# Splitting the subtraction of a high part over three engines in a grouped attention

**Profile.** One profiled execution on the slowest core, in us unless ns is written; L12 is line 12 of the kernel. 1 busy time (PEld: TensorE's weight loads), 2 busy tenths in 40 slices (PEclk: granted clock), 3 DMA queues, 4 the chain that ended last, 5 costly groups with the idle time before them and its releaser, 6 DMA issues.

```text
span 1154.6 us, 18380 instructions
## 1 busy us (share of the span) xinstructions
PE 1075.7 (93%) x6720; PEld 733.1 (63%) x6720; DVE 667.5 (58%) x1413; ACT 587.0 (51%) x1186; POOL 177.9 (15%) x515
## 2 busy tenths in 40 slices
PE   1899999999999999999999998968888699999998
PEld 1566666676666666666766656644454478888887
DVE  5656665656656566666556647556665465444443
ACT  0456666656666556666566643146766332222222
POOL 4321211112111112111111100024222000000000
PEclk9999999999999999999999997579999699999999
DMA  6000000000000000000000002000000000000001
GB/s 151 1 1 1 1 1 1 2 1 1 1 1 1 1 1 1 1 1 2 1 1 1 1 1 63 1 0 1 1 1 1 1 1 20 19 19 19 19 20 37
DMA packets 22752, 11.49 MB, mean 10 GB/s; under 512 B 7841, under 2 KB 22289, under 8 KB 22673
## 3 DMA queue, kind: packets, MB, share of 16 engines
q1 hardware_dynamic: 19553, 8.86, 3.0%
q10 hardware_dynamic: 3120, 1.57, 0.5%
HBM read 9.38 MB, written 1.05 MB: 9 GB/s over the span
## 4 chain that ended last, share of the span: by engine, by line
PE 86%; DVE 7%; ACT 4%; issue 2%; DMA 1%; POOL 0%; SPq 0%; ACTq 0%; DVEq 0%
PE ps L512 16%; PE ps L473 12%; PE ps L486 11%; PE ps L784 7%; PE ps L494 4%; PE ps L776 4%; PE ps L778 4%; PE ps L777 4%; PE ps L415 3%; PE ps L416 2%; PE ps L417 2%; PE ps L452 2%; ACT pT L928 2%; ACT pT L913 1%; PE ps L675 1%
## 5 line engine op out<-in xcount | busy, mean ns | idle before, releaser
L1137 DVE TENSOR_REDUCE nmax<-ps 128x1 f32<-128x666 f32 x256 | 206.0, 846 | 95.1 <-PE ps L473 95.1
L841 ACT ACTIVATE prob<-ps,nmax 128x666 f32<-128x666 f32 x256 | 207.4, 820 | 11.5 <-DVE nmax L1137 11.5
L512 PE MATMUL ps<-pT,v 128*64 128x512 f32 x768 | 192.4, 609 | 0.7 <-DVE big L1156 0.7
L486 PEld LDWEIGHTS ps<-consts,prob 128*128 128x128 f32 x1024 | 110.6, 142 | 107.5 <-ACT prob L841 67.3
L1150 DVE COPY pT<-ps 128x512 f32<-128x512 f32 x128 | 88.5, 692 | 149.9 <-PE ps L486 149.9
L473 PE MATMUL ps<-qk 64*128 64x334 f32 x1536 | 155.9, 334 | 1.2 <-issue 0.8
L857 ACT COPY pT<-ps 128x512 f32<-128x512 f32 x128 | 75.0, 586 | 155.7 <-PE ps L496 155.7
L486 PE MATMUL ps<-consts,prob 128*128 128x128 f32 x1024 | 141.9, 281 | 4.5 <-DVE v L1124 4.3
L473 PEld LDWEIGHTS ps<-qk 64*128 64x128 f32 x1536 | 119.7, 189 | 36.5 <-issue 27.0
L1443 POOL COPY prob_tail<-prob 128x26 f32<-128x26 f32 x256 | 53.1, 207 | 402.0 <-ACT prob L841 402.0
L1001 ACT ACTIVATE pT<-ps 128x512 f32<-128x512 f32 x64 | 38.3, 598 | 132.3 <-PE ps L778 125.8
(11 more groups left out here) (199 smaller groups left out, 1558.7 us busy)
## 6 DMA issues: line engine op xcount, KB each, us to landing
v<-in_L_ffn_w_dram SPq DMA_DIRECT2D x8, 176.0 KB, 2.3
v<-in_L_ffn_v_dram SPq DMA_DIRECT2D x8, 176.0 KB, 2.3
big<-in_L_xattn_Wkv_dram ACTq DMA_DIRECT2D x2, 512.0 KB, 9.3
v<-in_L_ffn_w_dram SPq DMA_DIRECT2D x16, 64.0 KB, 2.2
out_dram<-big SPq DMA_DIRECT2D x4, 256.0 KB, 2.3
x<-in_x_dram SPq DMA_DIRECT2D x1, 768.0 KB, 9.8
big<-in_L_xattn_Wq_dram ACTq DMA_DIRECT2D x1, 512.0 KB, 5.7
wo<-in_L_xattn_Wo_dram SPq DMA_DIRECT2D x1, 512.0 KB
```

The lines of the kernel that those rows point to most:

```text
L486: last = tr(ps[:, T0 + h, k * P:(k + 1) * P], prob[:, t % 3, h, k * P:(k + 1) * P], ident)
L512: last = mm(ps[DH0 * h:DH0 * h + DH0, PVB, :], v0[:, u // VP % 2, k, P * (u % VP) + DH0 * h:P * (u % VP) + DH0 * h + DH0], pT[:, u % 2, i, ...
L841: af(prob[:, t % 3, h, :].rearrange("p (c k) -> p c k", c=2), scores_view(h), ACT.Exp, bias=nmax[:, t % 3, h:h + 1], accum_out=den[:, t % ...
L1137: rd(nmax[:, t % 3, h:h + 1], scores_view(h), AX.XY, ALU.max, negate=True).then_inc(s["m_done"], 1)
```

**Starting point.**

- time, median of three: 1153.68 us
- profiled execution, own time: 1156.39 us
- its span: 1154.6 us
- PE / DVE / ACT / POOL busy: 1075.7 / 667.5 / 587.0 / 177.9 us
- granted TensorE clock, 742 to 760, 760 to 780, from 780 us on: 0.59, 0.78, 1.00
- one unit of the second attention, 793.51 to 801.50 us: 7.99 us

**Task.**

```python
x = x + xattn0(ctx, layernorm(x))                 # 16 heads of 64
x = x + routed_adapters(layernorm(x))
# the second attention, where the change is: x (4, 512, 128), ctx (4, 154, 128), 16 heads of 8
Q = split_heads(layernorm(x) @ Wq + bq)
K = split_heads(ctx @ Wk + bk)
V = split_heads(ctx @ Wv + bv)
scores = einsum('bhqd,bhkd->bhqk', Q, K) / sqrt(8)
scores = where(mask == 0, -1e9, scores)
out = einsum('bhqk,bhkd->bhqd', softmax(scores), V)
x = x + out @ Wo + bo
x = x + routed_ffn(layernorm(x))                  # 8 experts, width 352
```

**Patch.** ScalarE makes only the rounded copy. GpSimd multiplies it by the mask into a new tile `q_minus` (or `k_minus`), which takes the room of `q_full` (or `k_full`). VectorE adds the bias and `q_minus` to the projection that it reads from PSUM. The waits follow: TensorE holds the PSUM bank until VectorE has read it, where it was ScalarE before. The other edits are the new semaphores and the names of the two tiles.

```diff
@@ TensorE
             def q1_proj(y):
                 if y == 1:
-                    pe.wait_ge(s["q1_split"], 2)
+                    pe.wait_ge(s["q1_slots"], 1)
             def kv1_proj(y):
                 if y > 0:
-                    pe.wait_ge(s["k1_split"], 2 * y)
+                    pe.wait_ge(s["k1_slots"], y)
             def rows1(z):
                 if z + 1 < UNITS1:
-                    pe.wait_ge(s["q1_split"], 2 * (z + 2))
+                    pe.wait_ge(s["q1_slots"], z + 2)
                 if now and extra_of(u) is not None:
                     if next_one:
-                        pe.wait_ge(s["k1_split"], 2 * y + 2)
+                        pe.wait_ge(s["k1_slots"], y + 1)
@@ ScalarE
             def q1_split(y):
                 act.wait_ge(s["q1_proj"], y + 1)
                 if y > 0:
-                    act.wait_ge(s["q1_slots"], y)
-                for o in (q_full, q_high.bitcast(F32R)):
-                    af(o, ps[:, QB, :], ACT.Identity, bias=b_slots[:, 0, y % GH:y % GH + 1]).then_inc(s["q1_split"], 1)
+                    act.wait_ge(s["q1_minus"], y)
+                af(q_high.bitcast(F32R), ps[:, QB, :], ACT.Identity, bias=b_slots[:, 0, y % GH:y % GH + 1]).then_inc(s["q1_split"], 1)
             def k1_split(y):
                 act.wait_ge(s["kv1_proj"], y + 1)
                 if y > 0:
-                    act.wait_ge(s["k1_slots"], y)
-                for o in (k_full, k_high.bitcast(F32R)):
-                    af(o, ps[:, KB, 0:C], ACT.Identity, bias=b_slots[:, 1, y % GH:y % GH + 1]).then_inc(s["k1_split"], 1)
+                    act.wait_ge(s["k1_minus"], y)
+                af(k_high.bitcast(F32R), ps[:, KB, 0:C], ACT.Identity, bias=b_slots[:, 1, y % GH:y % GH + 1]).then_inc(s["k1_split"], 1)
@@ VectorE
             def q1_slots(y):
-                dve.wait_ge(s["q1_split"], 2 * y + 2)
+                dve.wait_ge(s["q1_minus"], y + 1)
                 if y >= GH:
                     dve.wait_ge(s["s1"], (G1 + 1) * (y - GH + 1))
-                stt(q_slots[:, y % GH, :], q_high, low_slots[:, 0:1], q_full, ALU.mult, ALU.add).then_inc(s["q1_slots"], 1)
+                stt(q_slots[:, y % GH, :], ps[:, QB, :], b_slots[:, 0, y % GH:y % GH + 1], q_minus, ALU.add, ALU.add).then_inc(s["q1_slots"], 1)
             def k1_slots(y):
-                dve.wait_ge(s["k1_split"], 2 * y + 2)
+                dve.wait_ge(s["k1_minus"], y + 1)
                 if y > 0:
                     dve.wait_ge(s["k1_diag"], 2 * y)
-                stt(k_slots.bitcast(F32R), k_high, low_slots[:, 1:2], k_full, ALU.mult, ALU.add).then_inc(s["k1_slots"], 1)
+                stt(k_slots.bitcast(F32R), ps[:, KB, 0:C], b_slots[:, 1, y % GH:y % GH + 1], k_minus, ALU.add, ALU.add).then_inc(s["k1_slots"], 1)
             def v1_spread(b):
-                dve.wait_ge(s["k1_split"], 2 * GH * b + 2)
+                dve.wait_ge(s["k1_split"], GH * b + 1)
@@ GpSimd
+            def take_high(y):
+                pool.wait_ge(s["q1_split"], y + 1)
+                if y > 0:
+                    pool.wait_ge(s["q1_slots"], y)
+                g.tensor_scalar(q_minus, q_high, low_slots[:, 0:1], None, ALU.mult).then_inc(s["q1_minus"], 1)
+                pool.wait_ge(s["k1_split"], y + 1)
+                if y > 0:
+                    pool.wait_ge(s["k1_slots"], y)
+                g.tensor_scalar(k_minus, k_high, low_slots[:, 1:2], None, ALU.mult).then_inc(s["k1_minus"], 1)
             for y in range(GH):
+                take_high(y)
                 spread(y)
...
             for y in range(GH, UNITS1):
+                take_high(y)
                 spread(y)
```

More of the change, by code:

```diff
@@ L219, in build @@
         vt = carve(2, GH, D)
-        q_full = carve(S)
+        q_minus = carve(S)
         q_high = carve(S)
-        k_full = carve(C)
+        k_minus = carve(C)
         k_high = carve(C)
@@ L271, in build @@
             wT_tr wT_done wb_done hw_done up_done x2_done second_loaded b_slots_done ctx1_ready
-            q1_proj q1_split q1_slots kv1_proj k1_split k1_slots k1_diag v1_zero v1_dve v1_pool
+            q1_proj q1_split q1_slots kv1_proj k1_split q1_minus k1_minus k1_slots k1_diag v1_zero v1_dve v1_pool
             max1 max1_taken rows1 q1_max s1 s1_taken pv1 o1_copied turned o_scaled backed oT_copied wo1 x3_done
```

**Forecast.** Two nearly tied loops, TensorE's and VectorE's, set the second attention's unit. Slots 0.7 us later, less 0.31 us slack, gave about 0.4 us in 13 units (5 us), plus three start units: 1160 us, between 1152 and 1169.

**After the run.** Run time went up by 1.4%.

The changed kernel took 1170.74 us (median of four, 1167.87 to 1172.18), the kernel before 1153.66 us: a ratio of 1.0143, 95% interval 1.0127 to 1.0159. That is 17 us slower, above the range of the prediction.

The account below looks back on a forecast made before the run.

Parts of the forecast that it names:

- The place of the loss: Second attention, 7.9 us unit: TensorE's chain through ScalarE's copies sets it; VectorE's maximum ends 0.31 us before TensorE goes on.
- The price of the product: GpSimd's 512-column product between ScalarE and VectorE: 575 + 384 x 1.67 = 1216 ns, so slots start 0.7 us later.
- The upper case: GpSimd's product with the whole 575 ns scaling with columns: the unit grows by over 1 us, kernel 1169 us.
- One growth for 13 units: Second attention: about 0.4 us in each of 13 units, 5 us; three at the start lose up to 0.5 us each.
- The k half adds nothing: GpSimd's k product, 154 columns, is ready before VectorE finishes the maximum ahead of it: no added time.
- VectorE reading PSUM costs what reading SBUF costs: VectorE making the slots: reading the projection from PSUM should cost it what it costs now.
- The other side: GpSimd's product at cast speed, 618 ns: unit loses up to 0.25 us, 1150.5 us; chance of faster by over 0.3%: 0.13.

**Why the direction was right and the size was wrong.**

**The main cause.** GpSimd's product of 512 columns takes 1.57 us and stands in series between ScalarE's copy of the q projection and VectorE's slots, behind which wait a maximum, TensorE's last score block, and with it the next unit. It takes the place of a 0.68 us ScalarE copy that is gone (about 0.6 us of it net: the pair took 1.26 us). The kernel went from 1153.7 to 1170.7 us. With the product on GpSimd replaced by a copy of 0.61 us, and the hand-overs and VectorE's read of PSUM left in place, it took 1154.6 us. With the product alone made quicker, by 0.52 us, it took 1161.9 us. The unit is the time from one addition of the maxima on VectorE to the next, for the same ordinary unit of each kernel.

| between ScalarE's copy and the slots | its time | ordinary unit | kernel |
|---|---|---|---|
| nothing (ScalarE's copy takes the mask) | 0 | 7.54 us | 1147.57 us |
| GpSimd copy (ScalarE's copy takes the mask) | 0.61 us | 7.96 us | 1154.58 us |
| GpSimd two-input product | 1.05 us | 8.31 us | 1161.93 us |
| GpSimd product by a column (the change) | 1.57 us | 8.86 us | 1170.74 us |
| kernel before: ScalarE copies twice | | 8.03 us | 1153.66 us |

In the two upper rows ScalarE's copy is 0.1 us longer (779 ns for 684), as it carries a scale operand. With that counted, the copy and what follows it in series take 1.39, 1.73 and 2.25 us in the second to fourth row: 0.34 and 0.52 us more, and the unit grew by 0.35 and 0.55 us. The Trainium skill, "ScalarE: Activation LUTs", section "What ACT_TABLE_LOAD costs", gives each per-partition pointer operand about 93 ns; the runs agree, with 95 ns.

**Step by step.** The forecast was 1160 us, between 1152 and 1169, slower as the likely outcome.

- *The place of the loss, two loops that nearly tie, with VectorE's 0.31 us behind TensorE's:* right. In the kernel before, the last score block began 0.31 us after VectorE's maximum had ended, right behind the value matmuls. In the changed kernel TensorE stood idle for 1.34 us until that maximum, and the value matmuls, now sooner, had long ended. VectorE's wait for the slots' input rose by 1.09 us (0.89 to 1.98), and 1.09 - 0.31 = 0.78 us is nearly all of the unit's 0.83.
- *The price of the product, put at 1.22 us:* this step failed. It started from the one row of a product with a scalar (575 ns at 128 columns) and added the slope of GpSimd's two-input products, 1.67 ns a column. The product by a column took 681 ns for 154 columns and 1570 for 512, so 2.48 ns a column. With 1.57 us in its place, the forecast's own sum has 0.73 us in the ordinary unit (0.83 was measured), and comes to about 1165 us. The 575 ns were already far above the 300 ns of a copy of that width in the kernel before, which hinted at a dearer column.
- *The upper case, the whole 575 ns growing with the columns, at 1169 us:* its own premise gives more. The product would take 2.3 us and the unit grow by 2.3 + 0.1 - 0.63 - 0.31 = 1.46 us, 19 us in 13 units: above 1173 us. The measured 1.57 us lies well below that 2.3 us, so the end of the range was set too low by its own premise.
- *One growth for 13 units, and up to 0.5 us in each of three at the start:* this failed too, and makes up the other 6 us of the miss: about 3 us in the first four intervals and about 3 us in four later ones, of which 1.9 us go with the lower clock (below). The first four intervals grew by 5.4 us, and four later ones by 1.12 to 1.74 us each, where six ordinary ones grew by 0.82 to 0.84 and the last by nothing. The first four follow the product's time as well: they took 31.8 us with nothing on GpSimd, 34.8 with the copy, 37.9 with the two-input product and 39.0 with the change, and 33.6 before. They are not the clock's doing in the main: with the q half alone they took 38.9 us at a mean granted clock of 0.74 from 740 to 790 us, where the kernel before had 0.75. Why they and the four later ones grew by more than the others was not tried.
- *The k half adds nothing:* right within what the times can tell. Alone it gave a ratio of 0.9998 (0.9984 to 1.0011); its profile has the stage 1.0 us longer.
- *VectorE reading PSUM costs what reading SBUF costs:* right. The instruction took a median of 751 ns, and 752 in the kernel before. With VectorE fed straight from ScalarE the kernel was 0.5% faster than before (ratio 0.9949), though TensorE's banks waited for VectorE as in the change.
- *The other side, a product at the price of a cast, 1150.5 us:* the kernel in which GpSimd only copies, 512 columns in 612 ns, took 1154.6 us. The four microseconds between are in part the ScalarE copy's 0.1 us for its scale (about 1.4 us over 14 units, an estimate) and in part the first units, which grew by 1.2 us where a gain was expected.

**What stays open.** The whole change took 3.6 us more than its q half alone, and the k half alone cost nothing that the times show. The traces show the whole change at a granted clock of 0.83 from 825 to 835 us and 0.66 from 865 to 870 us, and at 0.66 from 900 to 950 us, where the q half alone had 1.00, 1.00 and 0.73 and the kernel before 1.00, 1.00 and 0.76. The last eleven intervals took 100.1 us against 98.2, and the part behind the stage 268.2 us against 265.0. The 1.9 us between 100.1 and 98.2 lie wholly in the 7th, 8th, 11th and 12th interval, the four that overlap the two stretches at the lower clock.

The times of all executions point the same way. Those of the whole change took 1172.2, 1171.7, 1169.8 and 1167.9 us at mean granted clocks of 0.952, 0.956, 0.954 and 0.960. The q half alone took 1165.1 to 1167.8 us at 0.960 to 0.963: at 0.960, where there is one execution of each, it is 1167.9 against 1167.2 us. In one and the same kernel, the one with the GpSimd copy, four executions at 0.953 and 0.954 took 1158.9 to 1159.9 us, and six at 0.958 to 0.963 took 1152.1 to 1154.8. So 3.6 us are within the spread that goes with the clock, though the executions are too few to rule out a small cost of the k half beside the q half.

Why the clock was lower in one and not in the other was not found. Ahead of the first dip, from 795 to 825 us, TensorE was busy 24.54 of 30 us in the whole change. With the q half alone it was busy 23.51 us there, with the GpSimd copy 27.13 us, and both had 1.00 in the stretch that followed: its busy time does not tell them apart. Both falls come right behind a gap of TensorE: it was busy 1.02 us of the 2.5 us from 825.0 and 0.91 us of those from 862.5, and the mean granted clock was 0.65 and 0.66 in the 2.5 us that followed. But the q half alone had a like gap (1.15 us of the 2.5 from 822.5) and kept 1.00.

**What to carry to other kernels.**

An engine with 15% of its time busy is not a free helper: in a loop from engine to engine its latency counts in full, and here, beyond a copy of 0.61 us, each 0.1 us more on GpSimd cost about 0.1 us in an ordinary unit. Before such a move, look for the price of the same kind of instruction at two widths, and if there is only one, let the range hold the slope that puts all of it into the columns, worked through to the time (here that is above 1173 us, not 1169). Add up the units by kind: the first four and four later ones grew by more than the ordinary one that had been read. And look first whether an instruction that already runs can take the work along: a scale of ScalarE's copy did the product for 0.1 us, the step on GpSimd could go, and the kernel took 1147.6 us, 0.5% less than before the change.

**What the runs showed of the hardware.**

GpSimd's product by a per-partition column (one tensor input) is slower than its product of two tensors: 1570 against 1048 ns for 512 columns, 681 against 445 ns for 154. Between these two widths that is 2.48 ns a column against 1.68 ns, and a copy took 0.83 ns (612 ns for 512, 316 for 154). The Trainium skill, "GPSIMD Engine Reference", section 4.1, "Engine selection", calls one-input elementwise work on GpSimd roughly line rate. The copy here is in keeping with that (VectorE's copy of 512 columns out of PSUM took 692 ns in the kernel before); the product by a column is not, and here the measurement decides.
